# Rows placed in regions of their own expert, early blocks in the mixture of experts, transposes on the DMA, and a re-staged relational layer

## The chip, the cores and the metric

The kernel runs on one core of one Trainium2 chip. The metric is the time of one execution on the device in microseconds (us), the median of several runs.

## What is computed

The input x is 128 graphs of 64 nodes with 128 features, in fp32; adj is 128 x 64 x 64 integers, here only 0 and 1. Two layers are applied. Each is a graph layer and then a mixture of experts, each with a residual, and the input of each of the four parts is layer-normed. In outline, after the reference:

```
# layer 0, gated graph: 3 rounds over all nodes
m = h @ weight[i];  aggr = A^T @ m;  h = GRU(aggr, h)
# mixture of experts (8 experts, hidden 512, 2 of 8 used per node)
scores = x @ Wg^T + bg;  top 2, softmax over the two -> combine
out = sum_e combine[e] * (relu(x @ W1[e]^T + b1[e]) @ W2[e]^T + b2[e])
# layer 1, relational graph: loop part + one part per relation (adj == r)
sum_r (adj == r) @ ((x W + b_r) * sigmoid(x W Wg + bg_r))
# layer 1, mixture of experts with gelu and a layer norm of its own
```

With adj of 0 and 1 the parts for relations of 2 and more are empty; the kernel finds that on the device (the number `general`) and steps over them.

## The kernel before

The 8192 nodes are 64 tiles of 128, in 16 groups of 4 tiles (GT = 4; a group is 128 x 512 values). The residual stream X (fp32) and the normed rows ROWS (two fp16 halves, high and low, and a tag) stay in SBUF. A product in near fp32 is three fp16 products (`passes`, L342 to L344): high by high, high by low, low by high. The program is a row of stages, each a block with an end that all engines wait for:

1. **setup** and **first_norm**: loads, small constants, the first layer norm.
2. **gated_graph**: 48 steps in one order written out by hand, 4 iterations ("quads" of 4 groups) of 12 steps (3 rounds by 4 groups). A step m works on three groups at different depths: it turns and aggregates step m, runs the gates of step m-1, and forms the new state of step m-2. In round 0 of an iteration the state of a group comes in by `start` (PE, L770), two ScalarE copies (`begin`, L875, L877) and one VectorE difference (L976). In rounds 1 and 2 the state of a group is turned by PE (`turn_over`, L763) and copied out by ScalarE (`back`, L881); the change leaves these. Woven into the steps of iterations 1 to 3 is the **router** of the quad before: `end` adds the state to X (L783, L970), `stats` and `norms` make the layer norm (GpSimd takes the inverse root, L366), ROWS is split (L905, L377), PE turns it (`turn`, L792), ScalarE copies that out (L911), PE forms the scores. In step 7 `pick` finds the two experts of each row, in step 8 `rank` counts rows by matmul, in step 9 `place` gives each row its address. GpSimd then sends each tile twice (once for each expert) into the DRAM table `slots` by an indirect DMA (L615), 3 in a step. SP fills both tables `slots` with empty rows at the start of the stage (78 DMAs). After step 47 a **tail** follows: router of the last quad, splitting and turning of the expert weights W1 and W2 (L950, L859, L953, L1064), a count for `general` (L1072 to L1078), the mask of layer 1 (L1082), the gain (L1086), the kept weights of layer 1 (L962, L726), and the last 64 and some sends.
3. **experts** (first time): 39 blocks of 512 rows, each of one expert, `owner[b]`. SP loads a block transposed (L1186) and its tags (address of the result and share, L1190), PE goes up (L342 to L344), ScalarE activates and splits (L1272, L1277), VectorE makes the low half (L1290), PE goes down (L1240, L1242), VectorE adds the halves and multiplies by the share (L1304 to L1309), GpSimd sends the 4 tiles of result (L1210). Buffers are in rings of 3. Blocks of an expert are wherever `place` opened them, so no block is known to be complete before the last row is sent, and the stage starts when all 128 sends (two for each tile) have landed.
4. **relational**: 25 steps, again written out. VectorE's order in a step s is `mixture(s)` (adds what the experts gave, statistics), `values(s-1)`, `norms_a(s)`, `sums(s-2)`, `los_a(s)`, `v_los(s-1)`, `spread_c(s-2)`, `los_c(s-3)`, `scores(s-4)`, `norms_c(s-2)`, and the router for batches of 4, 4, 4, 2 and 2 groups. GpSimd takes three inverse roots in a step and sends 8 tiles in the steps behind a placed batch. The inner lines of VectorE's order:

```
            unrolled([(0, mixture), (1, values), (0, norms_a), (2, sums), (0, los_a), (1, v_los),
                      (1, general), (2, spread_c), (3, los_c), (4, scores), (2, norms_c)], after)
```

5. **experts** (second time), 6. **combine**: adds the results to X and stores it.

A DMA that is issued by SP, ScalarE or GpSimd takes the issuing queue for a while, and every wait on a queue holds all that is behind it.

## Time and profile before

| | |
|---|---|
| median of 3 runs | 1660.04 us (1658.19 to 1668.26) |
| the profiled execution, its own time | 1661.5 us |
| its span, first to last instruction | 1659.7 us |
| busy, share of the span | PE 58%, VectorE 62%, ScalarE 43%, GpSimd 47% |

Beside the span lie 1.8 us of start and end. No engine is near full over the span, so the stages have to be read one by one. In the rows below, DVE is VectorE, ACT ScalarE, POOL GpSimd, PEld the weight load of PE; "q" behind a name is its instruction queue; L12 is line 12 of the kernel before.

### The profile page before, as it was taken

Reading aid. Unit: us, or ns where it says so; the run is one execution under the profiler, and the core shown is the slowest. Engines: PE = TensorE matmul, PEld = TensorE weight load, DVE = VectorE, ACT = ScalarE, POOL = GpSimd, SP = SyncE. Lnnn points to the kernel's source line nnn. Section 1 sums busy time; section 2 is a strip of 40 time slices with the busy share of each in tenths; the row PEclk is TensorE's granted clock in tenths of the full one; section 3 lists DMA queues with packets and bytes.
Section 4 is the critical chain, followed back from the end, with each engine's and each line's share of the span. In section 5 each row is a group of like instructions: output and inputs, shape, how many; then the busy total and the mean of one; then the engine's idle time right before and its main releaser. Section 6 shows DMA issues by size and latency. Waiting matters only on the chain. (4 is left out here: it accounts for less than half of the span.)

```text
span 1659.7 us, 23930 instructions
## 1 busy us (share of the span) xinstructions
PE 966.5 (58%) x6939; PEld 560.5 (34%) x6940; DVE 1030.4 (62%) x2686; ACT 721.3 (43%) x1213; POOL 786.1 (47%) x763
## 2 busy tenths in 40 slices
PE   1059686777751509888878155443610198898850
PEld 1034343434421405555545023222310054455430
DVE  5967868678675525665656167677654066566645
ACT  0158555556642416665655032222310166566530
POOL 2312214546455823665655212174866445666560
PEclk9579888788875658999989555555555599999985
DMA  7067000000004433333331411021111233333209
GB/s 177 0 238 265 1 1 20 20 17 25 22 21 136 136 124 67 78 74 73 70 65 25 154 39 39 15 70 50 39 34 47 58 69 69 74 70 80 60 11 304
DMA packets 207838, 121.84 MB, mean 73 GB/s; under 512 B 136912, under 2 KB 182098, under 8 KB 207480
## 3 DMA queue, kind: packets, MB, share of 16 engines
q1 hardware_dynamic: 179048, 80.45, 19.0%
q0 software_dynamic: 18176, 33.88, 6.4%
q10 hardware_dynamic: 10512, 6.29, 1.4%
q8 instruction: 47, 0.77, 0.2%
q14 instruction: 55, 0.45, 0.1%
HBM read 37.11 MB, written 66.72 MB: 63 GB/s over the span
## 5 line engine op out<-in xcount | busy, mean ns | idle before, releaser
L615 POOL DMA_INDIRECT slots<-ROWS,pos x256 | 273.3, 1067 | 96.7 <-issue 70.4
L1210 POOL DMA_INDIRECT results<-e1ys,e1label x156 | 170.5, 1093 | 155.3 <-DVE e1ys L1309 110.4
L1210 POOL DMA_INDIRECT results<-e2ys,e2label x156 | 172.1, 1104 | 127.8 <-issue 74.1
L1118 POOL TENSOR_TENSOR a_gates<-a_gates,a_state 128x512 f32<-128x512 f32 x48 | 61.0, 1271 | 223.8 <-ACT a_gates L889 223.2
L1272 ACT ACTIVATE e1hf<-psum,VT 128x512 f32<-128x512 f32 x156 | 105.1, 689 | 114.6 <-PE psum L344 62.3
L1272 ACT ACTIVATE e2hf<-psum,VT 128x512 f32<-128x512 f32 x156 | 104.7, 688 | 95.9 <-PE psum L344 51.5
L1290 DVE SCALAR_TENSOR_TENSOR e2hs<-e2hf,e2hs 128x512 f16<-128x512 f32 x156 | 102.2, 689 | 57.9 <-ACT e2hs L1277 38.6
L1290 DVE SCALAR_TENSOR_TENSOR e1hs<-e1hf,e1hs 128x512 f16<-128x512 f32 x156 | 102.4, 689 | 45.8 <-ACT e1hs L1277 33.1
L1240 PE MATMUL psum<-W,e1hs 128*128 x624 | 115.2, 279 | 17.9 <-issue 13.4
L1240 PE MATMUL psum<-W,e2hs 128*128 x624 | 112.6, 275 | 11.8 <-issue 6.7
L1242 PE MATMUL psum<-W,e2hs 128*128 x624 | 108.0, 220 | 13.4 <-issue 12.1
L1242 PE MATMUL psum<-W,e1hs 128*128 x624 | 110.6, 223 | 7.4 <-issue 6.1
L342 PE MATMUL psum<-e2xT,W 128*128 128x512 f16 x156 | 61.9, 397 | 67.2 <-DMA e2xT<-slots 61.4
L1465 PE MATMUL psum<-ident,c_tok_a 128*128 128x128 f16 x128 | 16.5, 311 | 141.0 <-DVE c_tok_a L377 141.0
L1277 ACT ACTIVATE e2hs<-e2hf 128x512 f16<-128x512 f32 x156 | 94.3, 634 | 0.0
L1277 ACT ACTIVATE e1hs<-e1hf 128x512 f16<-128x512 f32 x156 | 94.2, 634 | 0.0
L342 PE MATMUL psum<-e1xT,W 128*128 128x512 f16 x156 | 63.4, 406 | 46.3 <-DMA e1xT<-slots 40.9
L342 PE MATMUL psum<-a_state,WHH 128*128 128x512 f16 x144 | 66.0, 458 | 37.8 <-ACT a_gates L886 37.3
L1240 PEld LDWEIGHTS psum<-W,e1hs 128*128 128x128 f16 x624 | 62.1, 100 | 33.0 <-issue 25.5
L1240 PEld LDWEIGHTS psum<-W,e2hs 128*128 128x128 f16 x624 | 61.2, 98 | 35.5 <-issue 28.6
L1304 DVE COPY e1both<-psum 128x512 f32<-128x512 f32 x39 | 26.9, 689 | 65.5 <-issue 43.2
L1242 PEld LDWEIGHTS psum<-W,e1hs 128*128 128x128 f16 x624 | 62.0, 100 | 14.2 <-issue 13.9
(330 smaller groups left out, 2742.1 us busy)
## 6 DMA issues: line engine op xcount, KB each, us to landing
slots<-W SPq DMA_DIRECT2D x78, 260.0 KB, 3.7
c_G<-results SPq DMA_DIRECT2D x32, 256.0 KB
d_G<-results SPq DMA_DIRECT2D x32, 256.0 KB, 6.3
slots<-ROWS,pos POOLq DMA_INDIRECT x256
kept<-a_norm SPq DMA_DIRECT2D x4, 1024.0 KB, 4.3
W<-kept SPq DMA_DIRECT2D x2, 2048.0 KB, 10.0
out_dram<-X ACTq DMA_DIRECT2D x16, 256.0 KB, 5.9
results<-e1ys,e1label POOLq DMA_INDIRECT x156
```

The source lines that it names most:

```text
L342: pe.matmul(out, lhs(0), rhs(0), start=start, stop=False, skip_group_check=True)
L615: pool.indirect_dma_start(out=slots, out_offset=bass.IndirectOffsetOnAxis(ap=k["pos"][:, c, t:t + 1], axis=0), in_=k["ROWS32"][:, t, :], i ...
L1118: pool.tensor_tensor(Z[p % 2][:, :], Z[p % 2][:, :], H[p][:, :], ALU.mult).then_inc(zh_sb, 1)
L1210: pool.indirect_dma_start(out=k["results"][m], out_offset=bass.IndirectOffsetOnAxis(ap=label[:, GT * b + q, 0:1], axis=0), in_=ys[b % RING ...
L1240: pe.matmul(YB[v][:, q // 2, :, q % 2, :], hs[j][:, 0, c, q * P:(q + 1) * P], W2[:, 0:2, w2], start=False, stop=False, skip_group_check=True)
L1242: t = pe.matmul(YB[v][:, q // 2, 0, q % 2, :], hs[j][:, 1, c, q * P:(q + 1) * P], W2[:, 0, w2], start=False, stop=c == CH - 1, skip_group_ ...
L1272: act.activation(hf[c][:, :], HB[c][:, :], func, bias=VT[:, bass.ds(e * CH + b1_col + c, 1)], scale=1 / PS).then_inc(h_f32, 1)
L1277: act.activation(hs[j][:, 0, c, :], hf[c][:, :], ACT.Copy, scale=AS).then_inc(h_hi, 1)
L1290: dve.scalar_tensor_tensor(out=hs[j][:, 1, c, :], in0=hf[c][:, :], scalar=AS, in1=hs[j][:, 0, c, :], op0=ALU.mult, op1=ALU.subtract).then_ ...
L1304: dve.tensor_copy(whole, YB[v][:, :, 0, :, :]).then_inc(y_half, 1)
L1465: i = pe.transpose(dst[:, s, q * P:(q + 1) * P], src[:, s, q, :], ident[:, :])
```

## The change

**Addresses.** `slots` gets one region of 8192 + 512 rows for each expert, so a row's address is the region's start plus its rank. `place` shrinks to seven operations on VectorE, and the tag of a row is written in two parts that don't depend on which of its two experts reads it: `label`, `relabel` and the filling of the tables fall away. Which block belongs to which expert is found in tables of their own (`early_table` after three quarters of the rows, `late_counts` and `late_table` in the experts).

**Early blocks.** Three quarters of the rows fill at least 15 whole blocks. These come first; the sends of the last quarter (32 for each mixture) go out from GpSimd in the experts stage, 4 ahead of the results of each of the first 8 blocks. SP copies an empty block behind the last row of each region (8 DMAs) before the sixteenth block is read. In relational 92 of the 128 sends are in the stage.

**Gated graph.** `start` with its copies, and the router's `turn` with its copy, become DMA transposes from SBUF to SBUF on SP's queue, 4 for each group; GpSimd adds the halves of the incoming state; the orders of ScalarE and VectorE in a step are changed; the router's parts are spaced by whole steps; the count for `general` is a maximum taken in the first 8 steps; the weights' first loads are issued by ScalarE.

**Relational.** 23 steps; stages lie one step further apart; both layer norms are applied by ScalarE, 4 activations for each; one inverse root of 12 columns in a step takes the place of three of 4; batches are of 2 groups; the router's parts are spaced by steps.

```diff
@@ gated_graph, SP
-            for slots in k["slots"]:
-                rows = slots.rearrange("(n p r) c -> n p (r c)", p=P, r=GT)
-                for n in range(k["NBLK"]):
-                    sp.dma_start(rows[n], flat(k["EMPTY"][:, :, :]).bitcast(I32)).then_inc(k["zeroed"], 16)
-            sp.wait_ge(end_ps, QUAD * QUADS)
...
+            def begin(g, p):
+                wait_from(sp, end_ps, g - QUAD + 1)
+                for q in range(GT):
+                    sp.dma_start_transpose(hT[p][:, :, q * P:(q + 1) * P], tile_of(ROWS, GT * g + q)[:, 0:2 * P])\
+                        .then_inc(begun[p], 16)
+
+            def turn(g):
+                sp.wait_ge(s_lo, g + 1)
+                wait_from(sp, s_ps, g - 1)
+                for q in range(GT):
+                    sp.dma_start_transpose(xT[g % 2][:, :, q * P:(q + 1) * P], tile_of(ROWS, GT * g + q)[:, 0:2 * P])\
+                        .then_inc(turned[g % 2], 16)
+
+            def step(m, it, l, p):
+                if l == 0:
+                    begin(QUAD * it + p, p)
+                if it and 2 <= m % PER < 2 + QUAD:
+                    turn(QUAD * (it - 1) + m % PER - 2)
@@ gated_graph, ScalarE
             def step(m, it, l, p):
                 if l:
                     back(2 * QUAD * it + QUAD * (l - 1) + p + 1, p)
-                else:
-                    begin(QUAD * it + p, p)
+                agg_high(m, p)
+                if m >= 1:
+                    reset(m - 1, (p - 1) % 2)
                 if m >= 2:
                     new(m - 2, p % 2)
-                act.wait_ge(agg_ps, m + 1)
-                act.activation(agg[p % 2][:, 0, :], AG[:, :], ACT.Copy).then_inc(agg_hi, 1)
+                if m >= 1:
+                    update(m - 1, (p - 1) % 2)
+                if it:
+                    router(it - 1, m % PER)
                 if m >= 2:
                     h_his(m - 2, (p - 2) % QUAD)
-                if m >= 1:
-                    gates(m - 1, (p - 1) % 2)
-                if it:
-                    router(it - 1, m % PER)
@@ gated_graph, GpSimd
             def step(m, it, l, p):
                 if l == 0:
+                    pool.wait_ge(begun[p], 64 * (it + 1))
+                    pool.tensor_tensor(H[p][:, :], hT[p][:, 0, :], hT[p][:, 1, :], ALU.add).then_inc(start_H, 1)
                     pool.wait_ge(start_H, QUAD * it + p + 1)
-
+                    if it:
+                        norm_root(QUAD * (it - 1) + p)
                 pool.wait_ge(z_sb, m + 1)
                 pool.tensor_tensor(Z[p % 2][:, :], Z[p % 2][:, :], H[p][:, :], ALU.mult).then_inc(zh_sb, 1)
-                if it and l == 0:
-                    norm_root(QUAD * (it - 1) + p)
@@ experts, SP
+            sp.wait_ge(sent[0], 16 * N_EARLY)
+            rows = {}
+            for b in ring:
+                rows[b] = load(b)
+                read_tags(b, rows[b])
             for b in range(NBLK):
+                if b == RING:
+                    sp.wait_ge(counted, 1)
+                if RING <= b < RING + E:
+                    tail(b - RING)
+                if b + RING == EARLY:
+                    sp.wait_ge(listed, 1)
+                    sp.wait_ge(tails, 16 * E)
+                    sp.wait_ge(sent[1], 16 * (N_ALL - N_EARLY))
                 if b + RING < NBLK:
                     sp.wait_ge(h_ps, 4 * b + 4)
-                    load(b + RING)
-                if b + 2 < NBLK:
-                    if b:
-                        sp.wait_ge(y_sb, b)
-                    tag(b + 2)
+                    rows[b + RING] = load(b + RING)
+                if 1 <= b and b + 2 < NBLK:
+                    read_tags(b + 2, rows.pop(b + 2))
@@ experts, GpSimd
+            for n in range(first, N_EARLY):
+                pass_on(n)
             for b in range(NBLK):
+                n = max(first, N_EARLY) + CARRY * b
+                for i in range(n, min(n + CARRY, N_ALL)):
+                    pass_on(i)
                 pool.wait_ge(y_sb, b + 1)
@@ relational, GpSimd
+            def step(s):
+                roots(s)
+                n = sum(SENDS[0:s])
+                for i in range(n, n + SENDS[s]):
+                    if i % (2 * T) == 0:
+                        pool.wait_ge(Q.placed, i // (2 * T) + 1)
+                    send(pool, k, k["slots"][1], sent, i)
@@ relational, ScalarE
+            def step(s):
+                if 0 <= s - 1 < NG:
+                    turned_a(s - 1, (s - 1) % 2)
+                if 0 <= s - 4 < NG:
+                    turned_b(s - 4)
+                if 0 <= s - 1 < NG:
+                    sig(s - 1, (s - 1) % 2)
+                if 0 <= s - 2 < NG:
+                    v_his(s - 2, s % 2)
+                if s < NG:
+                    norms_a(s, s % 2)
+                if 0 <= s - 3 < NG:
+                    norms_c(s - 3, (s - 3) % 2)
...
@@ relational, VectorE
+            def step(s):
+                if 0 <= s - 1 < NG:
+                    los_a(s - 1, (s - 1) % 2)
+                if 0 <= s - 4 < NG:
+                    los_c(s - 4)
+                if s < NG:
+                    mixture(s, s % 2)
+                if 0 <= s - 3 < NG:
+                    sums(s - 3, (s - 3) % 2)
+                if 0 <= s - 2 < NG:
+                    values(s - 2, s % 2)
+                if 0 <= s - 5 < NG:
+                    scores(s - 5)
+                router(s)
+                if s < NG:
+                    shifts_a(s, s % 2)
+                if 0 <= s - 3 < NG:
+                    shifts_c(s - 3, (s - 3) % 2)
+                if 0 <= s - 2 < NG:
+                    v_los(s - 2, s % 2)
+                    general(s - 2, s % 2)
```

## Rows read from the trace of the kernel before

**Rows 1.** Windows by stage: stretch, length, busy us (and instructions), clock, DMA share, GB/s.

```profile
282.00:388.00 106.00, 76.19 (x539) 41.88 (x537) 78.81 (x200) 61.20 (x99) 52.70 (x48) 0.86 0.07 21
619.90:926.00 306.10, 247.80 (x1794) 146.05 (x1794) 179.76 (x273) 177.00 (x312) 170.53 (x156) 0.90 0.31 62
926.00:1182.00 256.00, 119.81 (x790) 65.33 (x790) 168.42 (x723) 64.65 (x112) 97.36 (x125) 0.50 0.20 62
1223.00:1316.60 93.60, 3.87 (x58) 3.09 (x58) 27.49 (x136) 3.18 (x7) 63.98 (x66) 0.50 0.14 46
1316.60:1602.00 285.40, 242.54 (x1794) 142.92 (x1794) 178.29 (x272) 177.81 (x313) 164.31 (x149) 0.96 0.32 67
```

(The five sums are of PE, PEld, DVE, ACT, POOL; the clock is the mean one granted to TensorE, as a share of full speed.)

**Rows 2.** Timeline of GpSimd: first multiplication of iterations 1 and 2, and the last.

```profile
175.18 1.27 POOL L1118 TENSOR_TENSOR a_gates<-a_gates,a_state 128x512 f32<-128x512 f32 x1 [5.76 <-ACT a_gates L889]
282.11 1.27 POOL L1118 TENSOR_TENSOR a_gates<-a_gates,a_state 128x512 f32<-128x512 f32 x1 [1.93 <-ACT a_gates L889]
486.24 1.28 POOL L1118 TENSOR_TENSOR a_gates<-a_gates,a_state 128x512 f32<-128x512 f32 x1
```

**Rows 3.** Groups of VectorE in iteration 2 (282 to 388): busy, mean ns, idle before.

```profile
L989 DVE SCALAR_TENSOR_TENSOR a_toks<-a_gates 128x512 f32<-128x512 f32 x12 | 8.3, 688 | 14.4 <-ACT a_gates L897 14.4
L372 DVE TENSOR_SCALAR a_norm<-X,a_mv,a_rstd 128x128 f32<-128x128 f32 x16 | 4.6, 367 | 1.0 <-POOL a_rstd L366 0.9
...
L976 DVE TENSOR_TENSOR a_state<-a_state 128x512 f16<-128x512 f32 x4 | 2.8, 692 | 3.1 <-ACT a_state L877 3.0
```

**Rows 4.** The same view of ScalarE, the same iteration.

```profile
L905 ACT ACTIVATE ROWS<-a_norm 128x512 f16<-128x512 f32 x4 | 2.5, 630 | 12.7 <-DVE a_norm L372 12.7
```

**Rows 5.** Tail of the gated graph: timelines of VectorE and of SP's queue.

```profile
537.66 0.18 DVE L586 TENSOR_SCALAR owner<-q_own 128x39 int32<-128x39 f32 x1
564.08 2.29 DVE L1072 TENSOR_SCALAR a_norm<-ADJ 128x4096 f16<-128x4096 int32 x1
580.32 3.41 DVE L1086 TENSOR_SCALAR a_toks<-a_state,VT 128x512 f32<-128x512 f32 x8
588.09 27.01 SPq L726 DMA_DIRECT2D kept<-a_norm  x4
```

**Rows 6.** Relational: GpSimd's first inverse root in two neighbouring steps.

```profile
990.62 1.01 POOL L366 TENSOR_TENSOR c_rs<-c_mv,mhalf 128x4 f32<-128x4 f32 x1 [4.43 <-DVE c_mv L360]
1005.78 1.01 POOL L366 TENSOR_TENSOR c_rs<-c_mv,mhalf 128x4 f32<-128x4 f32 x1 [4.43 <-DVE c_mv L360]
```

**Rows 7.** Relational: groups of VectorE from 926 to 1182, as in rows 3.

```profile
L352 DVE BATCH_NORM_STATS2 c_st<-X 128x6 f32<-128x128 f32 x112 | 24.3, 279 | 1.2
...
L372 DVE TENSOR_SCALAR c_norm_a<-X,c_mv,c_rs 128x128 f32<-128x128 f32 x60 | 17.1, 350 | 3.1 <-POOL c_rs L366 3.1
...
L357 DVE BATCH_NORM_AGGREGATE c_mv<-c_st 128x2 f32<-128x6 f32 x112 | 10.5, 156 | 1.2
...
L1682 DVE TENSOR_TENSOR c_spread<-c_var_c,c_rs 128x4 f32<-128x4 f32 x13 | 2.1, 163 | 10.6 <-POOL c_rs L366 10.6
```

**Rows 8.** Relational: a group of ScalarE, 926 to 1316, as in rows 3.

```profile
L1556 ACT ACTIVATE c_sg<-psum 128x256 f32<-128x256 f32 x32 | 10.9, 389 | 11.4 <-PE psum L344 11.4
```

**Rows 9.** Relational: VectorE's first and last additions of the experts' results; GpSimd's last send.

```profile
941.86 1.42 DVE L1318 TENSOR_TENSOR X<-X,c_G 128x512 f32<-128x512 f32 x2 [14.28 <-DMA c_G<-results]
1182.27 1.40 DVE L1318 TENSOR_TENSOR X<-X,c_G 128x512 f32<-128x512 f32 x2
1311.07 0.96 POOL L615 DMA_INDIRECT slots<-ROWS,pos  x1 [0.30 <-issue]
```

**Rows 10.** SP's transposing loads in experts: min/median/max ns of their issues.

```profile
L1186 SPq DMA_TRANSPOSE e1xT<-slots x39: 1223/1228/2753, 619.9 to 880.2; - x39
```

**Rows 11.** Experts: PE's first matmul, and VectorE's products at two later blocks.

```profile
623.61 0.61 PE L342 MATMUL psum<-e1xT,W 128*128 128x512 f16 x1 [40.90 <-DMA e1xT<-slots]
661.28 0.69 DVE L1309 TENSOR_TENSOR e1ys<-e1both,e1label 128x512 f32<-128x512 f32 x1 [0.20 <-DVE e1both L1306]
739.35 0.69 DVE L1309 TENSOR_TENSOR e1ys<-e1both,e1label 128x512 f32<-128x512 f32 x1 [0.15 <-DVE e1both L1306]
```

879 lines of the change are left out of this document (485 added, 394 removed).

## The prediction, made before the changed kernel was run

> **What bounds the kernel now.** I read the windows by stage first [rows 1]. No engine fills a stage: in iteration 2 of the gated graph VectorE works 78.8 of 106.0 us, in relational 168.4 of 256.0, in the experts PE has 247.8 of 306.1. So in each stage it is a chain of waits, and I went to timelines and groups for that chain.
>
> Gated graph: GpSimd's multiplications mark the steps [rows 2]: 35 steps in 486.24 - 175.18 = 311.1 us, 8.89 each, 106.7 an iteration. VectorE is idle 27.2 us of an iteration. The groups say why [rows 3]: 14.4 us before L989, which waits for ScalarE's new gate; ScalarE had stood 12.7 us before its copy of the normed rows (L905) [rows 4], which waits for norms that VectorE makes late in the step. So ScalarE waits for VectorE in mid-step, and VectorE then for ScalarE. Another 3.1 us lie before L976.
>
> Tail: place ends at 537.66; then come the weights, the count and the mask, and the gain starts at 580.32 [rows 5]. The kept weights go out for 27 us behind that.
>
> Relational: clock 0.50 (TensorE at 1.2 GHz) throughout [rows 1], the same first root every 15.16 us [rows 6], and ahead of L1682 VectorE has waited 10.6 us in 13 times for roots [rows 7]: three round trips to GpSimd in a step. From the first addition (941.86) to that of the last group (1182.27) it is 240.4 us, then 130.1 until GpSimd's last send ends (1311.07 + 0.96) [rows 9]; there GpSimd is busy 64 of 93.6 us and VectorE 27 [rows 1]. A send costs 0.96 + 0.30 = 1.26 us [rows 9].
>
> Experts: 11 blocks in 78.1 us [rows 11], 7.1 each; PE is the fullest. GpSimd has 170.5 us of work, 1.09 for each of 156 results [rows 1], and is idle for nearly half.
>
> **The change, part by part.**
>
> Gated iterations. VectorE loses L976 (2.8 us busy and 3.1 idle an iteration [rows 3]) and, in place, some 12 small operations, the cheapest 0.18 us [rows 5], so 2 us. It has 78.8 - 2.8 - 2 = 74.0 us of work. Idle time: 27.2 - 3.1 - 14.4 - 1.0 = 8.7. The 14.4 go because the new gate now comes ahead of the router in ScalarE's order, and the norms (root of one step, L372 in the next) wait for nothing. ScalarE's first copies and the copy behind `turn` go, which it didn't need for the bound: it is busy 61.2 of 106 [rows 1]. PE loses the transposes, and is no bound either (76.2).
>
> What comes in is SP's: 16 transposes of the incoming state and 16 of the router in an iteration. No row shows one from SBUF with 128 rows. The nearest is the transposing load of 512 rows from DRAM, 1.23 us of issue [rows 10]. That bounds one from above; from below an issue could be nearly nothing. I take the upper end, the only measured one. In steps 2 and 3 eight fall into one step: 9.8 us against some 7.3, so 2.5 us late twice, 5 us (0 to 10) an iteration. Behind them on SP is nothing but the next transposes; those who wait are GpSimd (the sum that makes H) and PE's first products of the round. Landing at 3.7 us (load issued 619.9, first matmul 623.61 [rows 10, 11]) is covered, since a state is asked for a step or more ahead. GpSimd gets four additions more, 1.3 each at the price of L1118 [rows 2]; it is busy 52.7 of 106.
>
> Iteration: 74.0 + 8.7 + 5 = 87.7, say 88, which is 18.7 less than 106.7; over 35 steps -54. Iteration 0 has no router, and loses only half of L976's 5.9: -3. **Gated: -57**, between -20 (half the idle time of L989 comes back as waits for roots or transposes) and -75 (no SP cost, idle 4 us).
>
> The filling of `slots` (78 DMAs of SP at the start) falls away; only the first sends waited for it, a whole iteration later, so I cost it at nothing.
>
> Gated tail. Place shrinks and a router step goes to spaced steps: I put place 6 us earlier. The count for `general` took 564.08 to 575.7 [rows 5] and leaves the tail, but its loads share time with the splitting of W, which stays; I count 8 of its 11.6 us. ScalarE now issues the first loads of the weights, which takes from work that waits for DMA anyway. The 27 us of kept weights stay as they are and follow the gain. **-14** (-5 to -22).
>
> Relational loop. The path of a step afterwards, on VectorE and ScalarE: low halves of ROWS 0.69 (a 128x512 operation [rows 11]); mixture 1.42 [rows 9] + 4 x (0.279 + 0.156) = 3.16; sums 0.69 + 1.74 = 2.43; one root of 12 columns 1.01 [rows 6] with 0.5 for crossing; shifts three small ones of 0.16, 0.5. Then ScalarE applies both norms: eight activations of 128x128. The trace has none. A 128x256 one takes 0.389 [rows 8], a 128x512 one 0.630 [rows 4], so by the line through both one of 128 columns is 0.27; with twice that for pointer operands 0.54. I take 0.52, since scale and shift both come by pointer: 4.2. Sum 0.69 + 3.16 + 2.43 + 1.51 + 0.5 + 4.2 = 12.5. The router of a pair of groups takes some 20 small operations of 0.16 to 0.2, 4 us, 2 a step: 14.5. In this stretch the first three steps lack sums and router, 8.3 each. To the last group's addition: 3 x 8.3 + 12 x 14.5 = 199 against 240.4, **-41**. VectorE gives up L372's and its like's 4 x 0.35 twice a step, but they come back on ScalarE at a higher price: that the norms move gains nothing by itself; fewer root trips do.
>
> The Trainium skill (ScalarE: Activation LUTs, What ACT_TABLE_LOAD costs) gives 186 ns + 0.833 ns a column + 93 ns for each pointer operand, which makes an estimate of 0.48 us for such an activation, or 3.8 for eight. By that the step would be 0.4 us shorter.
>
> End of relational. The last group's own step 15, then seven steps without mixture and layer norm a, 44 us together (14.5 - 3.16 - 2.1 = 9.2 for three with the router, then less), and the early table 4.5: 64 us against 130. GpSimd no longer is the bound: 8 sends x 1.26 + 1.5 = 11.6 in a step of 14.5, and 36 of the 128 sends (46 us) are gone from the stage. -66. Against it the early sends still to land, +5. **Relational together: -102** (-85 to -118).
>
> PE turns the state of a group and ScalarE copies it out (`turn_over`, `back`) in both versions: nothing.
>
> Experts, each of two. Start, first values and table +1.5; the late table sits before VectorE's low halves of block 1, +2.5. The 32 late sends ride on GpSimd: 4 results x 1.3 + 4 sends x 1.26 = 10.3 us in each of the first eight blocks, against 7.1. Over eight it falls 25 us behind; the rings of 3 blocks absorb up to 3 x 7.1 = 21. Some 5 stay (0 to 25). The copies of an empty block behind each region are DRAM to DRAM on SP ahead of the sixteenth block; they are hidden behind 15 blocks' work. +9 each, **+18** (+5 to +40).
>
> Sum on the profiled execution's own 1661.5: -57 - 14 - 102 + 18 = -155, so 1506.5. That execution lies 1.5 above the median. I say 1507.
>
> **The rivals.**
>
> *A, the DMA transposes cost more than the issue row says.* The Trainium skill (VectorE: DVE Perf Modes, The three transpose paths) speaks against the change: a 128x128 transpose takes 390 ns on TensorE, 1309 ns by DMA. For a tile of two halves that would be an estimate of 2.6 us instead of 1.23. The trace has for 512x256 values only 1.23 of issue [rows 10]. As a mechanism: at twice the issue row, 2.5 to 2.6 us, SP needs 32 x 2.6 = 83 us in steps 0 to 5, and an iteration is 83 + 35 = 118, 30 more than forecast: 3 x 30 = 90, 1598. For it: SBUF as a source is not in the trace. Against: one issue moved four times as much.
>
> *B, the same transposes wait for one another, and the kernel is slower.* If one starts only when the one before has landed, at the 3.7 us above, an iteration is 32 x 3.7 + 35 = 153, 46 over today's 107: 3 x 46 = 139, with -98 from the rest: 1702. It decides from about 3.3 us a transpose. Against it: SP's loads in experts, issued back to back at 1.23.
>
> *C, relational's loop gains nothing*: PE at half clock and crossing waits between ScalarE and VectorE set its step at 16 us, as now; only its end gains. 1507 + 41 = 1548. For it: clock 0.50 through all of it [rows 1], longer ScalarE norms in series.
>
> *D, the late sends lie wholly on the path in experts*: 32 x 1.26 = 40 instead of 5, twice: 1507 + 71 = 1578. For it: VectorE's ring waits for GpSimd; against: GpSimd is idle for 135 of 306 us.
>
> *E, more is gained*: the gated iteration comes to 76 us, VectorE's work alone (-36), and relational steps are nearer 14: about 1470. That the change does nothing at all is nearly excluded: half of relational's end is GpSimd's sends, which are simply fewer.
>
> **How the numbers follow.** Forecast 0.47; A 0.08, B 0.03, C 0.20, D 0.07, E 0.15. 1% is about what a measurement of this kernel can tell. The range goes from just below E, 1465, to D, 1580, and leaves out A, B and the depth of E. Faster by over 1%: 0.95; within it 0.02 (between A and B); slower 0.03.
>
> **What the profile will show.** Right, if GpSimd's multiplications come every 7.3 us, L905's counterpart has no wait for norms, relational's first root comes every 13 to 15 us, SP starts its first load a few us behind relational's last place, sends stand between the results in the first eight blocks, and products come every 7.1 us from there. Wrong, if SP's queue shows transposes above 2 us, or PE's first products of a round wait for them; if VectorE's ring waits for GpSimd in experts; or if a step of relational still takes 16 us.

## The result: as slow as before, and the profile after

The changed kernel takes 1672.5 us (median of 33 runs, 1662.2 to 1687.7) where the kernel before takes 1661.7 on the same chips. The ratio is 1.0052, with a 95% interval of 1.0035 to 1.0068. Forecast was 1507, with 1465 to 1580 as the range. The prediction is wrong by its whole size.

The profiled execution has a span of 1663.1 us, against 1659.7. Cut at marks that both kernels have (GpSimd's last product of the gated graph, SP's first load and VectorE's last product of each experts stage), it gives:

| stretch | before | after | difference | forecast |
|---|---|---|---|---|
| start to last product of the gated graph | 486.2 | 476.8 | -9.5 | -57 |
| tail, to the first load of experts | 133.7 | 124.0 | -9.7 | -14 |
| experts 1, first load to last product | 291.7 | 332.1 | +40.4 | +9 |
| relational, to the next first load | 405.0 | 343.7 | -61.3 | -102 |
| experts 2 | 286.1 | 334.7 | +48.6 | +9 |
| combine | 57.0 | 51.9 | -5.1 | 0 |

So 80 us are saved in the two graph stages and 89 lost in the experts. These are differences of single profiled executions. In the five other profiled runs whose gated code is that of the changed kernel the last product of the gated graph lies at 477.7 to 484.0, in the two others with that of the kernel before at 483.3 and 485.6, so the -9.5 is the upper end of a gain of 0 to 9 us. The windows of the changed kernel, to be laid beside [rows 1] (PE, PEld, VectorE, ScalarE, GpSimd, clock, DMA share, GB/s); the first is iteration 2 of the gated graph, the third ten steps of relational:

```profile
293.57:389.56 95.99, 67.89 (x473) 33.71 (x472) 80.33 (x164) 54.07 (x86) 61.05 (x53) 0.91 0.18 45
600.70:945.00 344.30, 261.37 (x1794) 151.77 (x1794) 188.88 (x340) 175.97 (x312) 198.68 (x188) 0.86 0.32 68
1014.20:1181.30 167.10, 88.75 (x606) 47.55 (x606) 95.32 (x433) 82.11 (x168) 73.20 (x58) 0.50 0.16 49
1276.50:1611.00 334.50, 256.76 (x1794) 147.27 (x1794) 187.31 (x334) 178.03 (x313) 193.84 (x182) 0.88 0.31 70
```

**Gated graph.** GpSimd's products, first of iteration 1, first of iteration 2, last one, as in [rows 2]:

```profile
197.63 1.27 POOL L1176 TENSOR_TENSOR a_gates<-a_gates,a_state 128x512 f32<-128x512 f32 x1
293.57 1.37 POOL L1176 TENSOR_TENSOR a_gates<-a_gates,a_state 128x512 f32<-128x512 f32 x1
476.75 1.26 POOL L1176 TENSOR_TENSOR a_gates<-a_gates,a_state 128x512 f32<-128x512 f32 x1 [0.29 <-ACT a_gates L923]
```

An iteration takes 96 us, not 88. Iteration 0, which has no router, has got longer: it begins at 112.41 and takes 85.2 us where it took 67.6. VectorE's groups of iteration 2, the counterpart of [rows 3], say what filled the time:

```profile
L1028 DVE SCALAR_TENSOR_TENSOR a_toks<-a_gates 128x512 f32<-128x512 f32 x13 | 16.0, 1234 | 0.0
L1032 DVE TENSOR_TENSOR a_state<-a_toks,a_gates 128x512 f32<-128x512 f32 x12 | 10.1, 838 | 1.3
...
L1014 DVE TENSOR_TENSOR a_toks<-psum,a_toks 128x512 f16<-128x512 f32 x12 | 8.3, 690 | 9.6 <-ACT a_toks L914 8.0 <-issue 1.5
```

The wait of 14.4 us before the first of these (L989 before, L1028 now) is gone, as forecast. But the same instruction, with the same shape, now takes 1.23 us on average instead of 0.69. VectorE is busy 80.3 us where 74.0 were forecast, and idle 15.7 where 13.7 were. The issue of the DMA transposes costs what was put down for it: four in 5 us, 1.26 each. PE does wait for two of them in this iteration, 7.6 us in all; in g_order below it waits 9.4 us for three, and the iteration takes 85 us all the same.

```profile
209.61 5.03 SPq L765 DMA_TRANSPOSE a_norm<-ROWS  x4
```

**Relational.** Two neighbouring steps, by GpSimd's root of 12 columns, and ScalarE's timeline in the second of them:

```profile
1064.56 2.27 POOL L1545 TENSOR_TENSOR c_rs<-c_var,mhalf 128x12 f32<-128x12 f32 x1 [14.52 <-DVE c_var L1802]
1081.34 2.27 POOL L1545 TENSOR_TENSOR c_rs<-c_var,mhalf 128x12 f32<-128x12 f32 x1 [14.50 <-DVE c_var L1802]
```

```profile
1084.32 0.38 ACT L1685 ACTIVATE c_sg<-psum 128x256 f32<-128x256 f32 x1 [6.01 <-PE psum L360]
1086.90 0.38 ACT L1685 ACTIVATE c_sg<-psum 128x256 f32<-128x256 f32 x1 [2.19 <-PE psum L360]
1087.18 0.62 ACT L1711 ACTIVATE c_vs<-c_sg 128x512 f16<-128x512 f32 x1
1087.70 1.64 ACT L1690 ACTIVATE c_norm_a<-X,c_shift_a,c_rs 128x128 f32<-128x128 f32 x4
```

A step takes 16.78 us, more than the 15.16 of [rows 6]. ScalarE waits 8.2 us in it for PE's products at half clock, and the layer norm stands behind that wait. Four norms together take 1.64 us, less than the 2.08 put down. From the first addition (961.77) to that of the last group (1193.51) it is 231.7 us, against 240.4 in [rows 9] and 199 forecast. From there to the next first load it is 83.0 us against 134.3, so the end of the stage is 51 us shorter, forecast 61.

**Experts.** The products of the first stage, and a window of 16 us in it:

```profile
L1415 DVE TENSOR_TENSOR e1ys<-e1both,e1share x39: 691/691/694, 618.6 to 932.8; 128x512 f32<-128x512 f32 x39
```

```profile
627.00:643.00 16.00, 6.77 (x22) 1.69 (x21) 0.00 (x0) 0.00 (x0) 10.71 (x11) 0.62 0.23 67
```

From the first to the last product it is 314.2 us, before 274.5. VectorE and ScalarE do nothing at all in the window, PE makes 22 matmuls; in a full stretch it makes about 40 in 4 us. PE's timeline there:

```profile
634.11 0.27 PE L1325 MATMUL psum<-W,e1hs 128*128 x1 [0.33 <-issue]
635.55 0.38 PE L1323 MATMUL psum<-W,e1hs 128*128 x1 [1.18 <-issue]
635.73 0.31 PE L1325 MATMUL psum<-W,e1hs 128*128 x1
636.26 0.37 PE L1323 MATMUL psum<-W,e1hs 128*128 x1 [0.22 <-issue]
637.67 0.28 PE L1325 MATMUL psum<-W,e1hs 128*128 x1 [1.03 <-issue]
```

"issue" is idle time with no semaphore behind it: PE has its data and its buffers, and yet starts its matmuls one at a time. Four such pauses lie in the first ten blocks (626.7 to 643.3, 654.9 to 669.7, 681.4 to 696.1 and 706.4 to 717.0): 57 us in which PE makes 72 matmuls. In these ten blocks it is GpSimd that waits for VectorE's products, 21.6 us behind the first send of results, and the profile puts no wait of VectorE down to the DMAs of the results. GpSimd meanwhile, first and last of one row of 16 indirect DMAs and the first of the next:

```profile
620.07 1.27 POOL L1293 DMA_INDIRECT results<-e1ys,e1home  x1 [14.87 <-DVE e1ys L1415]
...
639.91 0.96 POOL L570 DMA_INDIRECT slots<-ROWS,pos  x1 [0.30 <-issue]
646.31 1.48 POOL L1293 DMA_INDIRECT results<-e1ys,e1home  x1 [5.44 <-DVE e1ys L1415]
```

The kernel before has the same thing, smaller. It also has rows of 8 to 12 result sends, where two or three blocks follow one another. Beside one of 11 sends, and behind it:

```profile
846.61 0.98 POOL L1210 DMA_INDIRECT results<-e1ys,e1label  x1 [2.16 <-issue]
...
860.08 1.14 POOL L1210 DMA_INDIRECT results<-e1ys,e1label  x1 [0.30 <-issue]
```

```profile
855.41 0.27 PE L1240 MATMUL psum<-W,e1hs 128*128 x1 [0.97 <-issue]
856.87 0.22 PE L1242 MATMUL psum<-W,e1hs 128*128 x1 [1.19 <-issue]
858.30 0.39 PE L1240 MATMUL psum<-W,e1hs 128*128 x1 [1.22 <-issue]
...
861.28 0.37 PE L1240 MATMUL psum<-W,e1hs 128*128 x1 [1.99 <-issue]
```

So a wait that no row of the prediction names could be read in the trace of before.

The first experts stage varies between profiles. With the same code the first to the last product is 314.2 us here, 321.0 and 320.1 (after_again, combo2), 309.9 (e_rows, with its copies changed), and 309.3, 305.4 and 298.9 (g_short, g_order, r_order), so what is lost against 274.5 is 24 to 47 us.

### The profile page after: what moved, and what is told of

It reads as the page before. It is cut to its first block and busy times, and to the rows that moved or that the text cites. A ratio compares the mean times of both kernels' runs of the same rounds, so it can differ in the third digit from the quotient of the medians.

```text
span 1663.1 us, 23983 instructions
## 1 busy us (share of the span) xinstructions
PE 976.1 (59%) x6685; PEld 544.6 (33%) x6686; DVE 991.3 (60%) x2486; ACT 746.1 (45%) x1300; POOL 777.9 (47%) x751
## 5 line engine op out<-in xcount | busy, mean ns | idle before, releaser
L1293 POOL DMA_INDIRECT results<-e2ys,e2home x156 | 168.6, 1081 | 133.0 <-DVE e2ys L1415 87.5
L1293 POOL DMA_INDIRECT results<-e1ys,e1home x156 | 167.5, 1074 | 134.6 <-DVE e1ys L1415 89.4
L1323 PE MATMUL psum<-W,e1hs 128*128 x624 | 123.9, 292 | 24.3 <-issue 22.7
L1323 PE MATMUL psum<-W,e2hs 128*128 x624 | 119.2, 284 | 24.4 <-issue 21.4
L1325 PE MATMUL psum<-W,e1hs 128*128 x624 | 118.1, 231 | 13.6 <-issue 13.4
L1325 PE MATMUL psum<-W,e2hs 128*128 x624 | 113.5, 226 | 21.1 <-issue 20.8
L1374 DVE SCALAR_TENSOR_TENSOR e1hs<-e1hf,e1hs 128x512 f16<-128x512 f32 x156 | 101.2, 688 | 25.6 <-ACT e1hs L1361 18.4
L1545 POOL TENSOR_TENSOR c_rs<-c_var,mhalf 128x12 f32<-128x12 f32 (+2 forms) x19 | 37.8, 1990 | 152.1 <-DVE c_var L1802 119.6
L1409 DVE TENSOR_SCALAR e1both<-psum 128x512 f32<-128x512 f32 x39 | 26.8, 687 | 111.0 <-remote 105.0
L1409 DVE TENSOR_SCALAR e2both<-psum 128x512 f32<-128x512 f32 x39 | 26.8, 688 | 94.8 <-remote 89.4
L358 PE MATMUL psum<-a_state,WHH 128*128 128x512 f16 x144 | 59.3, 412 | 35.3 <-DMA a_state<-ROWS 27.5
L1323 PEld LDWEIGHTS psum<-W,e1hs 128*128 128x128 f16 x624 | 64.6, 103 | 46.2 <-issue 36.2
L935 ACT ACTIVATE a_state<-a_state 128x512 f16<-128x512 f32 x48 | 30.2, 629 | 102.4 <-DVE a_state L1032 93.9
```

What stands on the lines that cost most here:

```text
L358: pe.matmul(out, lhs(0), rhs(0), start=start, stop=False, skip_group_check=True)
L935: act.activation(hT[p][:, 0, :], H[p][:, :], ACT.Copy).then_inc(h_hi, 1)
L1293: pool.indirect_dma_start(out=k["results"][m], out_offset=bass.IndirectOffsetOnAxis(ap=home[:, GT * b + q:GT * b + q + 1], axis=0), in_=ys ...
L1323: pe.matmul(YB[v][:, q // 2, :, q % 2, :], hs[j][:, 0, c, q * P:(q + 1) * P], W2[:, 0:2, w2], start=False, stop=False, skip_group_check=True)
L1325: t = pe.matmul(YB[v][:, q // 2, 0, q % 2, :], hs[j][:, 1, c, q * P:(q + 1) * P], W2[:, 0, w2], start=False, stop=c == CH - 1, skip_group_ ...
L1374: dve.scalar_tensor_tensor(out=hs[j][:, 1, c, :], in0=hf[c][:, :], scalar=AS, in1=hs[j][:, 0, c, :], op0=ALU.mult, op1=ALU.subtract).then_ ...
```

## The experiments

Ratios are to the kernel before, run on the same chip, since the chips differ by more than a per cent (before: 1643 to 1667 us). All kernels but those named b_ start from the changed one.

### g_order: the order within a gated step

```diff
@@ ScalarE, a step
+                if m >= 2:
+                    new(m - 2, p % 2)
                 agg_high(m, p)
+                if m >= 2:
+                    h_his(m - 2, (p - 2) % QUAD)
                 if m >= 1:
                     reset(m - 1, (p - 1) % 2)
-                if m >= 2:
-                    new(m - 2, p % 2)
-                if m >= 1:
                     update(m - 1, (p - 1) % 2)
...
-                if m >= 2:
-                    h_his(m - 2, (p - 2) % QUAD)
@@ VectorE, a step
+                if m >= 2:
+                    state(m - 2, p % 2, (p - 2) % QUAD)
                 agg_low(m, p)
+                if m >= 2:
+                    h_los(m - 2, (p - 2) % QUAD)
                 if m >= 1:
                     inner(m - 1, (p - 1) % 2)
```

> The changed kernel, with only the order within a gated step put back to that of before, on ScalarE (turned state, new gate, high half of the sum, high half of the new state, the other gates, router) and on VectorE (new state, low half of the sum, low half of the state, inner gate, router). Transposes, early blocks and relational stay changed. Theory 1: in the changed order every step is one serial round (new state on VectorE, its high half as the last thing ScalarE does, then the copy and the sum of the next step), and the two operations of VectorE that form the state, with both inputs in SBUF, run beside GpSimd's product and take 1.2 us instead of 0.69. Then the order put back takes iteration 0 from 85 to about 68 us, the later ones from 96 to about 88, and the whole is some 40 us faster than the changed kernel, near 1632. Theory 2: the DMA transposes set the gated steps. Then iterations 1 to 3 stay at 96 and only a few us are gained, near 1665.

Measured: 1607.5 us, ratio 0.977 (0.973 to 0.982), 46 us less than the changed kernel by the ratios. Iteration 0 takes 66.8 us, the later ones 84 to 85. The last product lies at 428.75: 57.5 us ahead of [rows 2], where the forecast had 57. VectorE's groups and the window of iteration 2:

```profile
L1027 DVE SCALAR_TENSOR_TENSOR a_toks<-a_gates 128x512 f32<-128x512 f32 x12 | 9.7, 810 | 3.1 <-ACT a_gates L931 2.1 <-issue 0.6 <-DVE X L1007 0.2
L1031 DVE TENSOR_TENSOR a_state<-a_toks,a_gates 128x512 f32<-128x512 f32 x12 | 9.5, 790 | 1.2
```

```profile
262.80:347.90 85.10, 66.77 (x477) 33.93 (x476) 73.46 (x164) 52.88 (x86) 59.98 (x53) 0.94 0.22 51
```

VectorE's work is 73.5 us (forecast 74.0) and its idle time 11.6 (forecast 13.7). Theory 1 holds: the two orders cost the stage all that was missed there. In the three combos below, which have the same gated orders, the last product lies at 428.6 to 430.4. The transposes are still on the DMA, so it wasn't they.

### g_short: GpSimd's product over 64 columns

```diff
-                pool.tensor_tensor(Z[p % 2][:, :], Z[p % 2][:, :], H[p][:, :], ALU.mult).then_inc(zh_sb, 1)
+                pool.tensor_tensor(Z[p % 2][:, 0:64], Z[p % 2][:, 0:64], H[p][:, 0:64], ALU.mult).then_inc(zh_sb, 1)
```

> The changed kernel, with GpSimd's product of gate and state made over 64 of its 512 columns; the other columns of the product are left out of the computation. Orders and waits stay. Theory 1 (VectorE's two-input operations stand still while GpSimd reads SBUF): L1028 and L1032 fall from 1.2 and 0.8 to 1.1 us to 0.69 each, some 8 us in an iteration, and up to 30 us over the stage. Rival: these operations are slow because they wait for the product itself; then L1028, which does not use the product, stays at 1.2 us.

Measured: ratio 0.9905 (0.989 to 0.992), 24 us less than the changed kernel. The groups of one iteration:

```profile
L1028 DVE SCALAR_TENSOR_TENSOR a_toks<-a_gates 128x512 f32<-128x512 f32 x12 | 8.7, 725 | 0.0
L1032 DVE TENSOR_TENSOR a_state<-a_toks,a_gates 128x512 f32<-128x512 f32 x12 | 8.3, 692 | 1.3
```

L1028 doesn't use the product, has no wait in the trace, and falls from 1.234 to 0.725 us when GpSimd's product beside it is short. GpSimd's product is not what L1032 waits for either: it ends at 324.56 in one step of the changed kernel, and L1032 starts at 325.21, behind L1028. So the two engines stand in each other's way. In the order of before, GpSimd's product ran beside an operation of VectorE that reads PSUM (L984, 0.69 us); in the changed order it runs beside the two that read both inputs from SBUF. The Trainium skill (SBUF — State Buffer, Who interferes with whom) says that a VectorE instruction with two SBUF inputs contends with a GpSimd instruction that reads SBUF, for a port pair that the two share and that is locked for one of them at a time. The trace agrees, with 1.23 us on average beside the long product and 0.73 beside the short one; the prediction should have applied that rule. Contention is about half of the gated loss: with it gone, an iteration takes 90 us; with the order put right as well as the contention eased, 85. The other half is put down to the serial round, which no run changes alone. In the changed order ScalarE makes the high half of the new state last, waits for VectorE there (25.6 us in iteration 2, 10.4 in g_order), and only then copies for the next sum.

### r_order: the norms ahead of the sigmoids

```diff
-                if 0 <= s - 1 < NG:
-                    sig(s - 1, (s - 1) % 2)
                 if 0 <= s - 2 < NG:
                     v_his(s - 2, s % 2)
                 if s < NG:
                     norms_a(s, s % 2)
                 if 0 <= s - 3 < NG:
                     norms_c(s - 3, (s - 3) % 2)
+                if 0 <= s - 1 < NG:
+                    sig(s - 1, (s - 1) % 2)
```

> The changed kernel, with ScalarE's order in a relational step changed: the copy of the values and both layer norms come ahead of the sigmoids of the next group, which wait for PE's products. Theory 1: a step of 16.8 us is a round over PE (low half, turn, copy, products at half clock, sigmoid, norms, low half), since the norms stand behind the sigmoids; without that it falls to about 14 us and the stage is some 35 us shorter, near 1637. Theory 2: VectorE's work and the roots set the step; then it stays at 16.8.

Measured: 1603.4 us, ratio 0.9766 (0.974 to 0.979), 47 us less than the changed kernel. From the fourth to the sixteenth root it is 162.0 us, 13.5 a step (forecast 14.5), and the stage is 51 us shorter in the profile, where 35 were expected. Two neighbouring roots, and ScalarE between them:

```profile
1020.83 2.27 POOL L1545 TENSOR_TENSOR c_rs<-c_var,mhalf 128x12 f32<-128x12 f32 x1 [10.65 <-DVE c_var L1802]
1034.21 2.27 POOL L1545 TENSOR_TENSOR c_rs<-c_var,mhalf 128x12 f32<-128x12 f32 x1 [11.11 <-DVE c_var L1802]
```

```profile
1023.78 1.65 ACT L1690 ACTIVATE c_norm_a<-X,c_shift_a,c_rs 128x128 f32<-128x128 f32 x4 [1.78 <-DVE c_shift_a L1774]
...
1028.20 0.64 ACT L1685 ACTIVATE c_sg<-psum 128x256 f32<-128x256 f32 x2
```

The norms now wait for VectorE's shifts alone, 1.78 us, and the sigmoids (L1685) find PE's products ready: no wait stands before them. Theory 1 holds; the round over PE set the step.

### e_rows: the copies behind the regions in short rows

```diff
-                sp.dma_start(slots[bass.ds(row, BLK), :], slots[k["DUMP"]:k["DUMP"] + BLK, :]).then_inc(tails, 16)
+                twos = lambda a: a.rearrange("(n t) c -> t n c", t=2)
+                sp.dma_start(twos(slots[bass.ds(row, BLK), :]), twos(slots[k["DUMP"]:k["DUMP"] + BLK, :]))\
+                    .then_inc(tails, 16)
```

> The changed kernel, with each of the 8 copies of an empty block behind a region (DRAM to DRAM, 264 KB) written as rows of 528 bytes, even rows first, instead of one run of 270336 bytes. The same bytes go to the same places. Theory 1: the long runs (16 KB packets) hold the DMA queues by which PE's instructions come, and PE stands 16 us after each pair of copies, four times in each of the two experts stages. With short rows these pauses shrink to a few us, and the whole is 60 to 100 us faster than the changed kernel, near 1590. Theory 2: the pauses come from GpSimd's late sends on the path, four more in each of the first eight blocks; then nothing changes, 1672.

Measured: ratio 1.0114 (1.008 to 1.015), no gain. The pauses are there as before, four in the first stage, up to 21 us from one product to the next. My first reading of the pauses, which put them down to the long runs of these copies because two were issued ahead of each, falls. That the copies as such don't make them e_tailsend shows.

### e_tailsend: the late sends of the first mixture in the gated tail

```diff
@@ gated_graph, GpSimd, behind the last early send
+            for i in range(2 * T):
+                pass_on(QUADS - 1, i)
```

> The changed kernel, with the 32 late sends of the first mixture made by GpSimd in the tail of the gated graph, where it is idle for 77 us, and none in the first experts stage. Everything else of that stage stays: early blocks, tables, the 8 copies behind the regions. Theory 1: the sends in a row with the results keep GpSimd busy 20 us at a time, and PE's instructions then come one in 0.7 us. Then from the first to the last product of the first experts stage it is some 275 us again instead of 314, the second stage stays at 316, and the whole is 35 to 40 us faster than the changed kernel, near 1612 where before is 1643. Theory 2: the copies behind the regions stop PE. Then the first stage stays near 314.

Measured: ratio 0.995 (0.992 to 0.999), some 17 us less than the changed kernel and not the 35 to 40 expected. The first experts stage is as it was before, with the copies, regions and tables still in it:

```profile
L1417 DVE TENSOR_TENSOR e1ys<-e1both,e1share x39: 691/691/766, 643.3 to 917.8; 128x512 f32<-128x512 f32 x39
```

That is 274.5 us, that of before. To the tenth is luck: combo and combo3, which have no late sends in this stage either, take 284.9 and 278.7. With the late sends it was 299 to 321 in every profile, so they are the loss of that stage, or all but a few us of it. But the tail grew from 124.0 to 145.0 us. Its last small matmuls of PE, beside GpSimd's 32 sends, which end at 588.9:

```profile
583.05 0.39 PE L899 MATMUL psum<-VT,a_state 128*128 128x1 f32 x2 [1.58 <-issue]
...
585.88 0.58 PE L899 MATMUL psum<-VT,a_state 128*128 128x1 f32 x2 [1.24 <-issue]
588.71 0.16 PE L899 MATMUL psum<-VT,a_state 128*128 128x1 f32 x1 [2.25 <-issue]
...
591.53 6.36 PE L899 MATMUL psum<-VT,a_state 128*128 128x1 f32 x30 [1.94 <-issue]
```

While these sends run, one or two matmuls in 1.4 us; once they have ended, 30 in 6.4. The gaps go with the sends to another stage. They are not all of the 21 us: VectorE's splitting of W2 starts 81.1 us behind the last gated product, where it was 72.7, ahead of the first gap. And a row alone doesn't make gaps at once: beside the same row, which began at 540.2, PE makes 60 matmuls in 6.6 us at 544.3 and 52 in 5.7 us at 566.1. The gaps come from 573 on.

### b_double: the kernel before, with result sends made twice

```diff
             for b in range(NBLK):
                 pool.wait_ge(y_sb, b + 1)
+                for q in range(GT if b < 8 else 0):
+                    pool.indirect_dma_start(
+                        out=k["results"][1 - m],
...
+                        oob_is_err=False).then_inc(doubled, 16)
```

> The kernel before, with each of the 4 result sends of the first 8 blocks of both experts stages made twice, the second time into the result table of the other mixture. There are no late sends, regions or copies in it. Theory 1 (a long unbroken row of indirect DMAs of GpSimd starves PE of instructions): pauses of 10 to 16 us in PE appear with gaps between single matmuls, and each stage gets some 30 to 40 us longer, 1710. Rival (GpSimd's 10.4 us for a block is simply the bound, absorbed by the rings): 8 x 3.3 = 26 less 21 of the rings, 5 to 25 us for each stage, and PE has no gaps between single matmuls, it waits for a buffer.

Measured: 1745.6 us, ratio 1.051 (1.047 to 1.055), +85 us, more than expected. The stages grow by 48.4 and 50.7 us. Pauses stand between the 2nd and 3rd product (21.6 us), the 4th and 5th, the 6th and 7th, as in the changed kernel, with PE's single matmuls in them:

```profile
L1317 DVE TENSOR_TENSOR e1ys<-e1both,e1label x39: 691/692/693, 634.2 to 957.1; 128x512 f32<-128x512 f32 x39
```

```profile
653.14 0.38 PE L1242 MATMUL psum<-b2rows,ones 2*128 x1 [1.04 <-issue]
654.57 0.37 PE L1248 MATMUL psum<-W,e1hs 128*128 x1 [1.05 <-issue]
...
657.38 0.37 PE L1248 MATMUL psum<-W,e1hs 128*128 x1 [1.83 <-issue]
```

Added indirect DMAs in GpSimd's rows are enough to make the pauses and the loss, without anything else of the change.

### b_busy: the kernel before, with GpSimd's time but no DMAs

```diff
                 pool.wait_ge(y_sb, b + 1)
+                for i in range(4 if b < 8 else 0):
+                    pool.wait_ge(idled, 4 * b + i + 1)
+                    pool.tensor_tensor(idle[:, 2, :], idle[:, 0, :], idle[:, 1, :], ALU.mult).then_inc(idled, 1)
```

> The kernel before, with four products of GpSimd on a tile of its own (1.3 us each, no DMA) ahead of the result sends of the first 8 blocks of both experts stages; the time of GpSimd in a block is that of b_double, without its added sends. Theory 1 (it is the row of indirect DMAs that starves PE): no pauses of 10 to 16 us; the stages get 5 to 15 us longer at most each, 1680 at most where before is 1663. Rival (GpSimd's time as such is what is missed, through the ring of results): the stages get as long as in b_double, +48 and +51 us, 1745.

Measured: ratio 1.036 (1.029 to 1.042), +60 us: neither was right. From first to last product the stages grow by 45 and 36 us, so GpSimd's time without added DMAs, 11.4 us for a block, costs much of what b_double's 10.4 cost. The products take 5.6 to 6.7 us for four, and from the 5th to the 9th block a product comes every 11.4 us: GpSimd is the bound, and VectorE waits for result buffers (32.3 us on their DMAs in 108). Three buffers don't hide eight blocks of it. Beside GpSimd's products VectorE's own product, with both inputs in SBUF, takes 1.56 us instead of 0.69, so the contention of g_short is in this run too. There is one pause all the same, 16.5 us between two products (739.55 and 756.11). It lies where GpSimd works off its backlog, in a row of 20 result sends (724.9 to 751.6):

```profile
724.88 1.28 POOL L1215 DMA_INDIRECT results<-e1ys,e1label  x1 [0.16 <-issue]
...
750.68 0.97 POOL L1215 DMA_INDIRECT results<-e1ys,e1label  x1 [0.30 <-issue]
757.57 0.97 POOL L1215 DMA_INDIRECT results<-e1ys,e1label  x1 [5.92 <-DVE e1ys L1314]
```

### e_gaps: the rows of indirect DMAs broken up

```diff
+                if n < N_ALL:
+                    rest(6 * b + 1)
                 for i in range(n, min(n + CARRY, N_ALL)):
                     pass_on(i)
+                if n < N_ALL:
+                    rest(6 * b + 4)
```

`rest` is three products of GpSimd on a tile of its own, without a DMA.

> The changed kernel, with three products of GpSimd on a tile of its own (some 3.8 us, no DMA) set between the result sends and the late sends of the first eight blocks, and again behind the late sends. GpSimd then has no more than 4 sends in a row. Theory 1 (PE's instructions run short only in a long unbroken row of indirect DMAs): the gaps of 0.3 to 2 us between PE's matmuls go, PE waits for a free buffer instead, and in spite of 7.6 us more work of GpSimd in a block the first eight blocks take hardly longer than the 14 us each that they take now. Rival (each indirect DMA costs PE its share, however spaced): the gaps stay, and the eight blocks take 7 us each more.

Measured: ratio 1.051 (1.045 to 1.057). The blocks come every 18.5 us, GpSimd's time for one (8 DMAs, 6 products); my 14 were wrong, and in time the rival is nearer. But the gaps have gone as long as the rows are broken up. From 677.5 to 751 PE waits for VectorE, VectorE for buffers:

```profile
DVE e1both L1421 <- DMA results<-e1ys,e1home: 50.2, 4, 13.1
PEld psum L1329 <- issue: 28.7, 4, 7.6
PE psum L1329 <- DVE e1both L1423: 26.7, 4, 7.2
```

The four entries of "issue" on PEld are weight loads ahead of those same four waits, one in a block; between single matmuls there is none. Behind these blocks, in a row of 20 result sends (762.2 to 788.8), the gaps are back from 780.8 on. So two costs have to be told apart: GpSimd's time when it is the bound, and PE's gaps beside a long row of indirect DMAs. How long a row has to be isn't a fixed figure: in the changed kernel the gaps begin 7 to 9 us into a row (the first at 627.5, the row began at 620.1), here and in b_busy 17 to 19 us into it. e_gaps and b_busy also make the DMAs rarer in time, and leave PE waiting for buffers, so whether the length of a row or the number of DMAs in a stretch matters is not separated by any run.

### combo, combo2, combo3: what is worth keeping

combo has g_order, r_order, e_tailsend, and in relational:

```diff
-    return [0 if s < first else 4 * BATCH if s < NG else CARRY for s in range(n)]
+    return [0 if s < first else 4 * BATCH for s in range(n)]
```

> The changed kernel with the two orders put right (gated steps as in g_order, relational's norms ahead of the sigmoids as in r_order), the first mixture's late sends in the gated tail, and 120 of the second's 128 sends within relational, 8 in each of its last 15 steps. If the causes are separate, the gains add up against the changed kernel: 44 + 48 + 38 + some 30 = 160, near 1490. If they overlap, it stays above 1530.

> As combo, but the first mixture's late sends stay in the first experts stage, as in the changed kernel. In e_tailsend the move of these sends cut that stage by 40 us and gave 25 us back in the tail and some at the start, so here I expect 10 to 20 us more than combo's 0.940 of the time before: a ratio of 0.947 to 0.955.

Measured: combo 1555.9 us, ratio 0.940 (0.936 to 0.945); combo2 0.945 (0.938 to 0.951). Together the gains are some 108 us against the changed kernel (1.0052 less 0.940, of 1663), not 160. What was measured one by one does add up: 46 for g_order, 47 for r_order and 17 for e_tailsend are 110. Two of the four expected terms were too high: e_tailsend's 38, and some 30 for the added sends in relational. These win next to nothing: from the last product of experts 1 to the next first load it is 327.3 us, in r_order 293.1, so 34 more, and the second experts stage is 29 shorter by them (282.8 from first to last product, 312.0 in r_order). combo2 was expected 10 to 20 us behind combo; the difference of the ratios is 8 us and within their intervals.

combo3 breaks up the row in the tail (the cut is against combo):

```diff
             for i in range(2 * T):
+                if i == 8:
+                    pool.wait_ge(w_ps, 16)
+                if i == 12:
+                    pool.wait_ge(w_ps, 32)
+                if i == 16:
+                    pool.wait_ge(b_ps, 1)
                 pass_on(QUADS - 1, i)
```

> As combo, with the 32 late sends of the first mixture broken up in the tail of the gated graph: 8 at once, 4 when PE has turned W1, 4 when it has turned W2, 16 when it has made the biases of layer 1. Theory 1 (PE is starved only in a long unbroken row of sends): the gaps of 1 to 2 us between PE's small matmuls in the tail go, the tail is 15 to 25 us shorter than in combo, and the ratio to before is 0.925 to 0.932. Rival (the sends cost the tail their time, however spaced): it stays at 0.940.

Measured: 1542.3 us, ratio 0.929 (0.924 to 0.934), the best of all, 7% under the kernel before. From the last product of the gated graph to the first load it is 129.6 us, in combo 139.0. That is 9 us less, not 15 to 25. PE's part of it is 12 us: its last small matmul of the tail (L903) comes 99.0 us behind the last gated product, in combo 111.2, and the gaps among these matmuls are gone. The profiled executions differ by 8 us in all, the ratios by 19; the profiles don't place the difference, and the two kernels ran on different chips. It confirms the tail's share of the mechanism in direction, not in size.

after_again set the changed kernel beside e_gaps, b_busy and combo2.

> The changed kernel as it is, on the chip of this call, so that the other three can be set against it: a ratio of 1.005 to before, first to last product of the experts stages 314 and 316 us.

Measured: ratio 1.0073 (1.004 to 1.010), 321 and 319 us from first to last product. The pauses are there in this profile too.

## Why the prediction was wrong

**Gated iterations, -57, came to -9.5.** One step failed: "The 14.4 go because the new gate now comes ahead of the router in ScalarE's order". They did go. But the prediction took out the wait and didn't follow the rest of the new order: its 74.0 us of work were 80.3, and its 13.7 idle were 15.7. It never asked which of VectorE's operations now lie beside GpSimd's product (+8 us in an iteration for L1028 and L1032 alone), nor what comes after ScalarE's last wait of a step. g_order puts that right: 73.5 of work, 11.6 idle, and -57.5. That this meets the forecast to half a us is luck: the first iteration starts 5 us later and gains 1 where 3 were put down, the other steps gain 61 where 54 were, and profiles of the same code differ by a few us.

**DMA transposes.** The upper end of 1.23 us of issue held (1.26). Rivals A and B are excluded. The 5 us put down for transposes that come late are not measured apart.

**Gated tail**, -14 forecast, -9.7 measured: within its range.

**Relational, -102, came to -61.** The end was right in kind and 10 us short in size (-51 against -61). The loop, -9 where -41 was forecast, was rival C: a step of 16.8 us, and its cause is the one named there, PE at half clock and ScalarE's norms in series. The forecast's path summed VectorE's and ScalarE's work and left out what ScalarE waits for ahead of the norms, PE's products. r_order takes that wait off the path and gives 13.5 a step. The root of 12 columns was taken at 1.01 us, the price that [rows 6] shows for 4 columns, and is 2.27: over 12 steps of the forecast's own path that makes 15 us (an estimate). It didn't set the step of the changed kernel, where a root ends at 1083.61 and ScalarE waits for PE until 1084.32. The 0.5 for crossing had no row; in r_order it is about 0.2 (VectorE's c_var ends at 1034.06, the root lasts from 1034.21 to 1036.48, the first shift starts at 1036.51). And 1311.07 + 0.96 - 1182.27 is 129.8, not 130.1; nothing hangs on that.

**Experts, +18, came to +89.** Two steps failed. "GpSimd is idle for nearly half" treated its DMAs as free to others: PE's gaps, 57 us of pauses in the first ten blocks, had no term and no rival, though the trace of before shows them beside its rows of 8 to 12 sends. And "the rings of 3 blocks absorb up to 3 x 7.1 = 21": b_busy shows blocks go at GpSimd's pace from the fifth on. How the loss divides between the two isn't shown. GpSimd's own time for eight blocks is 8 x 10.4 = 83 us where PE's pace is 57, so up to 26 of the 40 us of a stage could stay without any gap (an estimate). Rival D put the sends' own 1.26 us wholly on the path, which makes 18 + 71 = 89 for both stages, the measured number to the us. That is luck: its sign was VectorE waiting for GpSimd, and here VectorE waits for PE, and GpSimd for VectorE.

**The sum.** No single rival came true. The prices of C (+41) and D (+71) did together, with the gated loss (+48) that had no rival: 1507 + 160 = 1667, though D's mechanism did not. The chances treated rivals as if only one could happen, and 0.95 for "faster" came of that. What could have been known beforehand: the order written out for each engine, which is checked by asking of every wait what now stands behind it, and PE's gaps beside GpSimd's rows of sends, which the trace of before has.

## What to carry to other kernels

When an order is changed, go through each engine's new order once more and ask of every wait, old ones too, what now stands behind it: two of three losses here were old waits with new work behind them. Move indirect DMAs of GpSimd into idle time only in short groups, a few at a time, with waits on the progress of PE between them (combo3 won by that), and first look in the trace of before for gaps between PE's matmuls beside the rows that it has already. Keep GpSimd's operations on SBUF beside operations of VectorE that read PSUM.

## What the runs showed of the hardware

- Beside a long unbroken row of GpSimd's indirect DMAs (1.27 us each), PE starts single matmuls mostly 0.7 to 1.4 us apart, at times over 2, with nothing to wait for that the profile shows; in a full stretch they come every 0.1 to 0.2 us. In the changed kernel it begins 7 to 9 us into a row, in b_busy and e_gaps 17 to 19, and it ends 1.5 to 2.5 us behind the row. Rows of 8 to 12 in the kernel before have it for a few us. Four in a row, with 4 us of products between, showed no such gaps (e_gaps). What PE's sequencer waits for isn't in the trace; its DMA packets of kind "instruction" aren't named by engine, and none lies in the pause from 626.7 to 643.3. The Trainium skill (Runtime: NRT & Kernel Launch, Instruction fetch mechanics) says that each engine's sequencer fetches its instructions by a DMA queue of its own, in blocks of 16 KiB; whether these fetches are what the row delays, no run here shows.
- A VectorE operation with both inputs in SBUF takes 1.23 us on average, and up to 1.70, instead of 0.69 beside a product of GpSimd of 1.27 us.
- An inverse root on GpSimd costs by its columns: 1.01 us for 4, 1.67 for 8, 2.27 for 12.
- An activation of 128x128 with scale and bias from SBUF takes 0.48 us by its own record, and four back to back 1.63.
